# Value product on f16 high and low parts of probabilities and values from batch 4 on

### What is the reference?

```python
Q, K, V = proj(Wq), proj(Wk), proj(Wv)          # x: (8, 256, 512), 16 heads
att = softmax((Q @ K.T / sqrt(16) + b) * m + (1 - m) * -1e30)
y = (att @ V) -> (8, 256, 512)                  # channels as rows again
gate, up = y @ Wg.T, y @ Wu.T                   # 512 -> 4096
out = (gelu_tanh(gate) * up) @ Wd.T             # 4096 -> 512
return x + out
```

### What does the change do?

For batches 4 to 7 the exponentials go to a buffer of two (p_new), one for each half of a key tile. GpSimd casts such a half to f16 (the high part), and VectorE subtracts the high part from it and writes the difference as f16 (the low part), one score step later in its queue. Both parts lie in a ring of three key tiles. The values are written as f16 too, high part by ScalarE, low part by VectorE; the ones that sum the probabilities, and zeros, are set in the high rows by GpSimd once. A step of the value product is twelve f16 matmuls in place of four f32 ones: high by high, value high by probability low, value low by probability high, on the same four column groups and into the same bank. Batches 0 to 3 keep f32.

```diff
+HALVED = 4
...
         p_exp = big[:, :].rearrange("p (k e i q) -> p k e i q", k=TT, e=2, i=2)
+        p_new = big[:, 0:2048].rearrange("p (n e q) -> p n e q", n=2, e=2)
+        p_half = big[:, 2048:8192].bitcast(f16).rearrange("p (s c e i q) -> p s c e i q", s=3, c=2, e=2, i=2)
...
         v_rows = wide[:, 2 * stack:2 * stack + 2 * v_words].bitcast(f32).rearrange(
-            "p (k h d) -> p k h d", k=TT, h=NHEAD)
+            "p (u n d) -> p u n d", u=2, n=TT * UNIT_HEADS)
+        v_half = wide[:, 2 * stack:2 * stack + 2 * v_words].rearrange(
+            "p (u n c d) -> p u n c d", u=2, n=TT * UNIT_HEADS, c=2)
...
+        def v_at(g, e, i, k):
+
+            h = head_of(g, e, i)
+            return h // UNIT_HEADS, UNIT_HEADS * k + h % UNIT_HEADS
...
+        def half_slot(b, g, k):
+
+            return (4 * (4 * (b - HALVED) + g) + k) % 3
...
+            def p_high(b, g, k, i):
+
+                kk = 4 * (4 * b + g) + k
+                pool.wait_ge(av_done, kk - 2)
+                wait_apart(pool, pool_spare, exp_done, 2 * kk + i + 1)
+                nc.gpsimd.tensor_copy(p_half[:, half_slot(b, g, k), 0, :, i], p_new[:, i]).then_inc(p_hi_s, 1)
+
+            def clear_v(u):
+
+                wait_apart(pool, pool_spare, av_done, 16 * (HALVED - 1) + 8 * u + 8)
+                nc.gpsimd.memset(v_slice(u)[:, :, 0, DH:32], 0.0).then_inc(v_cleared, 1)
+                wait_apart(pool, pool_spare, v_cleared, u + 1)
+                nc.gpsimd.memset(v_slice(u)[:, :, 0, DH:DH + 1], 1.0 / Y_SCALE).then_inc(v_summed, 1)
...
+                elif step[0] == "S" and b >= HALVED:
+                    p_high(b, g, int(step[1]), int(step[2]))
+                elif step in ("V0h", "V1h") and b + 1 - int(step[1]) == HALVED:
+                    clear_v(int(step[1]))
...
-                nc.scalar.activation(v_rows[:, :, u * UNIT_HEADS:(u + 1) * UNIT_HEADS, 0:DH],
-                                     p_misc.rearrange("p (k h d) -> p k h d", k=TT, h=UNIT_HEADS),
+                if b >= HALVED:
+                    nc.scalar.activation(v_slice(u)[:, :, 0, 0:DH],
+                                         p_misc.rearrange("p (n d) -> p n d", d=DH),
+                                         ACT.Copy, scale=scale).then_inc(v_hi_s, 1)
+                    return
+                nc.scalar.activation(v_rows[:, u, :, 0:DH], p_misc.rearrange("p (n d) -> p n d", d=DH),
                                      ACT.Copy, scale=scale).then_inc(v_ready, 1)
...
                     bank = score_bank(b, i)
+                    if b >= HALVED:
+                        n = 8 * (q - 4 * HALVED) + 2 * k + i
+                        wait_from(act, p_lo_s, n - 1)
+                        nc.scalar.activation(p_new[:, i], psum[:, bank:bank + 2, :], ACT.Exp,
+                                             scale=SCORE_SCALE).then_inc(exp_done, 1)
+                        continue
...
+            def p_low(b, g, k, i):
+
+                kk = 4 * (4 * b + g) + k
+                dve.wait_ge(p_hi_s, 2 * (kk - 16 * HALVED) + i + 1)
+                dve.wait_ge(av_done, kk - 2)
+                slot = p_half[:, half_slot(b, g, k), :, :, i]
+                nc.vector.tensor_tensor(slot[:, 1], p_new[:, i], slot[:, 0], ALU.subtract).then_inc(p_lo_s, 1)
+
+            def v_low(b, u):
+
+                dve.wait_ge(v_hi_s, 2 * (b - HALVED) + u + 1)
+                nc.vector.scalar_tensor_tensor(out=v_slice(u)[:, :, 1, 0:DH],
+                                               in0=p_misc.rearrange("p (n d) -> p n d", d=DH),
+                                               scalar=1.0 / W_SCALE, in1=v_slice(u)[:, :, 0, 0:DH],
+                                               op0=ALU.mult, op1=ALU.subtract).then_inc(v_ready, 1)
+
+            late = None
             for kind, b, g, step, arg in schedule():
+                if kind == "attention" and (step[0] == "S" and b >= HALVED or (b, step) == (B, "A2")):
+                    if late:
+                        p_low(*late)
+                    late = (b, g, int(step[1]), int(step[2])) if step[0] == "S" else None
...
+                elif step in ("V0h", "V1h") and b + 1 - int(step[1]) >= HALVED:
+                    v_low(b + 1 - int(step[1]), int(step[1]))
...
+            def product_v_halves(b, g, k):
+
+                q = 4 * b + g
+                pe.wait_ge(p_lo_s, 8 * (q - 4 * HALVED) + 2 * k + 2)
+                if k == 0:
+                    pe.wait_ge(v_ready, 2 * b + g // 2 + 1)
+                    pe.wait_ge(v_summed, g // 2 + 1)
+                    wait_from(pe, y_norm, q)
+                for n, (c, d) in enumerate(((0, 0), (0, 1), (1, 0))):
+                    for e in range(2):
+                        for i in range(2):
+                            r = 64 * e + 32 * i
+                            last = nc.tensor.matmul(p_av[r:r + 32, :], v_half[:, *v_at(g, e, i, k), c, :],
+                                                    p_half[:, half_slot(b, g, k), d, e, i, :],
+                                                    start=(k == 0 and n == 0), stop=(k == TT - 1 and n == 2))
+                last.then_inc(av_done, 1)
+
             def product_v(b, g, k):
 
                 q = 4 * b + g
+                if b >= HALVED:
+                    product_v_halves(b, g, k)
+                    return
...
-                        last = nc.tensor.matmul(p_av[r:r + 32, :], v_rows[:, k, head_of(g, e, i), :],
+                        last = nc.tensor.matmul(p_av[r:r + 32, :], v_rows[:, *v_at(g, e, i, k), :],
```

More of the change, by code:

```diff
@@ L168, in build @@
         v_ready = sem("v_ready")
+        v_hi_s = sem("v_hi_s")
+        v_cleared = sem("v_cleared")
+        v_summed = sem("v_summed")
+        p_hi_s = sem("p_hi_s")
+        p_lo_s = sem("p_lo_s")
         qk_out = [sem("qk_out0"), sem("qk_out1")]
@@ L336, in wait_apart, with v_slice @@
             eng.reg_mov(spare, 0)
+        def half_slot(b, g, k):
+            return (4 * (4 * (b - HALVED) + g) + k) % 3
+        def v_slice(u):
+            return v_half[:, u]
         def group_free(eng, n):
```

### What did one profiled run look like?

One profiled execution on the slowest core, in us unless ns is written; L12 is line 12 of the kernel. 1 busy time (PEld: TensorE's weight loads), 2 busy tenths in 40 slices (PEclk: granted clock), 3 DMA queues, 4 the chain that ended last, 5 costly groups with the idle time before them and its releaser, 6 DMA issues.

```text
span 1466.5 us, 18840 instructions
## 1 busy us (share of the span) xinstructions
PE 1406.4 (96%) x7376; PEld 553.6 (38%) x7376; DVE 662.5 (45%) x857; ACT 750.4 (51%) x856; POOL 304.7 (21%) x242
## 2 busy tenths in 40 slices
PE   4788899999999999999999999999999999999999
PEld 1222233334333343343333343343433344444444
DVE  5677776777767733433343334344342111111111
ACT  1455576677666666555556655555666621111110
POOL 3011133444334421110111121011111111111110
PEclk8788899999999999999999999999999999999999
DMA  3421424533344225322123224330122224232220
GB/s 104 113 73 42 139 73 140 167 138 109 129 142 146 106 105 195 112 97 87 65 79 118 87 87 132 99 132 34 81 87 86 87 86 144 88 145 112 86 87 29
DMA packets 51146, 152.93 MB, mean 104 GB/s; under 512 B 7777, under 2 KB 21217, under 8 KB 51057
## 3 DMA queue, kind: packets, MB, share of 16 engines
q1 hardware_dynamic: 48463, 150.52, 29.8%
q10 hardware_dynamic: 2593, 1.20, 0.3%
HBM read 113.66 MB, written 37.77 MB: 103 GB/s over the span
## 4 chain that ended last, share of the span: by engine, by line
PE 85%; DVE 4%; ACT 3%; issue 3%; DMA 2%; ACTq 2%; POOL 2%; SPq 0%; DVEq 0%; POOLq 0%
PE psum L932 14%; PE psum L933 13%; PE psum L934 13%; PE psum L980 8%; PE psum L902 8%; PE psum L982 8%; PE psum L981 8%; PE psum L888 4%; PE psum L854 4%; PE psum L832 3%; ACTq L412 1%; PE psum L842 1%; POOL dq_w L419 1%; DVE maxima L728 1%; DVE w_ring L433 1%
## 5 line engine op out<-in xcount | busy, mean ns | idle before, releaser
L660 ACT ACTIVATE big<-psum 128x1024 f32<-128x1024 f32 x256 | 260.4, 1024 | 278.7 <-PE psum L888 273.3
L932 PE MATMUL psum<-y_hi,w_ring 128*128 128x512 f16 x1024 | 389.6, 380 | 0.0
L933 PE MATMUL psum<-y_lo,w_ring 128*128 128x512 f16 x1024 | 388.1, 379 | 0.0
L934 PE MATMUL psum<-y_hi,w_ring 128*128 128x512 f16 x1024 | 388.1, 379 | 0.0
L552 POOL TENSOR_TENSOR in_lo<-inter,in_hi 128x512 f16<-128x512 f32 x128 | 149.7, 1170 | 913.1 <-ACT in_hi L642 913.1
L728 DVE TENSOR_REDUCE maxima<-psum 128x2 f32<-128x1024 f32 x192 | 233.9, 1223 | 222.7 <-PE psum L854 222.6
L768 DVE SCALAR_TENSOR_TENSOR inter<-psum,gelu 128x512 f32<-128x512 f32 x128 | 88.4, 690 | 253.9 <-PE psum L934 244.1
L980 PE MATMUL psum<-w_ring,in_hi 128*128 128x512 f16 x512 | 194.5, 380 | 3.9 <-ACT gelu L635 3.9
L982 PE MATMUL psum<-w_ring,in_lo 128*128 128x512 f16 x512 | 194.0, 379 | 0.0
L981 PE MATMUL psum<-w_ring,in_hi 128*128 128x512 f16 x512 | 194.0, 379 | 0.0
L778 DVE SCALAR_TENSOR_TENSOR acc<-psum,acc 128x512 f32<-128x512 f32 x128 | 88.3, 691 | 227.0 <-PE psum L982 226.1
(11 more groups left out here) (70 smaller groups left out, 906.2 us busy)
## 6 DMA issues: line engine op xcount, KB each, us to landing
w_ring<-w_parts SPq DMA_DIRECT2D x96, 768.0 KB, 6.9
w_parts<-w_ring SPq DMA_DIRECT2D x32, 768.0 KB, 4.2
dq_scales<-scales SPq DMA_DIRECT2D x32, 384.0 KB
qk_parts<-wide SPq DMA_DIRECT2D x62, 128.0 KB
wide<-qk_parts SPq DMA_DIRECT2D x62, 128.0 KB
small<-x SPq DMA_DIRECT2D x8, 512.0 KB, 4.8
acc<-x SPq DMA_DIRECT2D x4, 1024.0 KB, 7.2
out<-acc SPq DMA_DIRECT2D x16, 256.0 KB, 5.8
```

Source lines behind the costliest of these rows:

```text
L660: nc.scalar.activation(p_exp[:, k, :, i], psum[:, bank:bank + 2, :], ACT.Exp, scale=SCORE_SCALE).then_inc(exp_done, 1)
L932: nc.tensor.matmul(dst, w[:, 0, k % 2, cols], hi, start=(k == 0), stop=False)
L933: nc.tensor.matmul(dst, w[:, 0, k % 2, cols], lo, start=False, stop=False)
L934: return nc.tensor.matmul(dst, w[:, 1, k % 2, cols], hi, start=False, stop=(k == TT - 1))
```

### How long did it take before?

| | |
|---|---|
| time, median of 3 runs | 1469.43 us (1468.28 to 1470.05) |
| profiled execution, time | 1468.29 us |
| profiled execution, span | 1466.5 us |
| TensorE matmul busy | 1406.4 us, 96% |
| VectorE, ScalarE, GpSimd busy | 662.5 us, 750.4 us, 304.7 us |
| value product (L902), TensorE busy | 140.8 us in 1024 records |
| exponentials (L660), ScalarE busy | 260.4 us in 256 |
| share of TensorE in the chain that ended last | 85% |

### Did it help?

Change in run time: -1.0%.

The changed kernel takes 1454.01 us, median of 4 runs (1453.0 to 1458.95); the kernel before, run beside it, 1469.7 us. The ratio is 0.9896, with a 95% interval of 0.987 to 0.9921, that is 12 to 19 us less: faster by about one per cent, clear of the noise. The forecast was 1458 us, range 1454.5 to 1467.

The account below looks back on a forecast made before the run. The prediction took TensorE to bound the changed stretch: 1469.4 us, less 12 us for shorter value product steps, plus 1 us for VectorE's queue, gave 1458.4, stated as 1458 us, range 1454.5 to 1467 us.

Parts of the forecast that it names:

- The bound: In the stretch where the change acts, TensorE sets the pace; one key tile of value product costs it 1.00 us.
- The saving of a step: Value product on TensorE: three f16 passes replace four f32 passes, 0.21 us saved per key tile, 13.6 us over 64.
- the same 0.15 us of start: Each value product step on TensorE: some 0.15 us of switching and start-up, taken as equal for f32 and f16.
- a deduction for twelve instructions that may not overlap as well as eight: Value product on TensorE: twelve shorter instructions may overlap less well than eight long ones, so 12 us counted, not 13.6.
- The queue of VectorE: Low part mostly fills VectorE's idle time before maxima; 1 us allowed for late inter products and a late freed up bank.
- The added work: 128 pieces of 128x1024 each: about 1.5 us a piece for GpSimd's cast, up to 1.4 us for VectorE's pass.
- The slow case: Low part waits in VectorE's queue; 64 units of two middle chunks lose 0.4 us each, 26 us, 1483 us; slower: 0.13.

### Why was the prediction right in its direction and too small in its size?

The time fell because one of four passes of TensorE was taken out of each of 64 steps of the value product (a step multiplies one key tile's probabilities by the values), in a stretch where nothing but TensorE sets the pace: it was busy there without a gap, at a granted clock of 1.00, before and after. A step took 1.00 us before and 0.76 us after; from the first changed step to the last the kernel took 656.85 us before and 642.08 us after, 0.234 us less for each of 63 steps, and the rest of the program did not change. With a fourth f16 product put back a step took 0.98 us and the stretch 655.67 us, so the f32 product had the price of four f16 passes and a little more.

- **The bound.** That TensorE bounds this stretch, and that a step saved there is saved in the end, was right. The part behind the last step took 274.6 us in both.
- **The saving of a step.** Forecast: three passes of 0.213 us and the same 0.15 us of start, so 0.21 us saved, 13.6 us in all. Measured: 0.234 us, 15.0 us in all. The pass is 0.216 us, by the kernel with four products (the rows that the forecast named show 0.22 us, not 0.213). The rest is 0.02 us a step by which sixteen f16 matmuls were shorter than the eight f32 records. If an f32 pass also takes 0.216 us, the fixed part is about 0.14 us with f32 against 0.12 us with f16, and not the same; no run separates the pass from the start in the f32 step.
- **The step that failed: a deduction for twelve instructions that may not overlap as well as eight.** It took 1.6 us off the saving of 13.6 us, with no row behind it. Twelve matmuls ran in 0.83 us, and with sixteen the extra pass cost 0.216 us, no more than a full matmul. No such loss exists here.
- **The queue of VectorE.** One us was allowed for inter products that come late. Measured: nothing. With the split of the probabilities (120 of its 128 pieces) added to the kernel of before, f32 product kept, the stretch stayed at 656.85 us; with the split of the probabilities left out of the changed kernel it stayed at 642.08 us. The added work was estimated at up to 1.4 us a piece on VectorE and 1.5 us on GpSimd; it took 1.50 and 1.14 us on average from 700 to 1000 us. On VectorE it lies mostly in the idle time before the maxima, which fell there from 94.0 to 24.1 us.
- **The sum.** 1.4 us of saving too little, 1.6 us for overlap and 1.0 us for the queue make 4.0 us: the forecast of 1458 us should have been 1454.4, and 1454.01 was measured, just under the lower end of 1454.5. That the time fell on this side of the end is chance, as runs of the changed kernel lie between 1453.0 and 1458.95 us; that the saving was forecast too small is not, as the two traces differ by 14.8 us against the 11 us forecast. The allowances were added to the middle of the forecast; as risks they belonged in the range.
- **The slow case,** VectorE waiting in its queue for the exponential and the cast and then freeing the up bank late, at 1483 us, did not come to pass, and the reason is the delay of one score step: VectorE waited 2.8 us for casts in all. With the subtraction queued in its own score step it waited 349.7 us, and the kernel took 1585.67 us. The mechanism is real, but its place and its size were misjudged: TensorE waited 71.5 us for the maxima, whose bank pair came free late, and only 6.4 us for inter products; the lower clock that followed on its waits cost some 34 us more.

### What carries over to other kernels?

Where TensorE never waits, count the passes it has to stream: three f16 products in place of an f32 product of four passes save one pass a step, and the split of the operands cost nothing here, as it fit in the idle time of engines that are not the bound. Queue such helper work one step after the work it depends on, so that an engine with an in-order queue finds its inputs ready; here the same subtraction cost nothing one step late, and queued at once it made the stretch 124 us longer. To measure a gain of one per cent, compare the distance between two marks of the changed stretch in two traces rather than two times.

### What was not expected of the hardware?

VectorE's subtraction of 128x1024 (L838) takes 1.21 us when it starts while GpSimd rests, and longer by nearly the rest of GpSimd's operation when it starts within one: 81 of the 128 in the changed kernel took 1.21 to 1.22 us, the other 47 took 1.35 to 2.54 us. Timelines of VectorE and of GpSimd in the changed kernel:

```profile
1095.59 1.22 DVE L838 TENSOR_TENSOR big<-big 128x1024 f16<-128x1024 f32 x1
...
1097.85 2.04 DVE L838 TENSOR_TENSOR big<-big 128x1024 f16<-128x1024 f32 x1
...
1111.16 1.35 DVE L838 TENSOR_TENSOR big<-big 128x1024 f16<-128x1024 f32 x1
```

```profile
1097.67 1.15 POOL L589 TENSOR_TENSOR in_lo<-inter,in_hi 128x512 f16<-128x512 f32 x1
...
1110.28 1.16 POOL L589 TENSOR_TENSOR in_lo<-inter,in_hi 128x512 f16<-128x512 f32 x1
1111.38 1.39 POOL L562 CAST y_hi<-y_f 128x256 f16<-128x256 f32 x1
```

At 1097.85 us the subtraction starts 0.18 us into a GpSimd operation of 1.15 us and takes 2.04 us. At 1111.16 us it starts when GpSimd's operation has 0.28 us left, and takes 1.35 us. At 1111.38 us it is the other way round: GpSimd's cast of 256 columns, 0.40 us before the change, starts behind a subtraction and takes 1.39 us. Neither engine is the bound, so it costs no time here.

The Trainium skill, page "SBUF — State Buffer", section "Who interferes with whom", says that a VectorE instruction with two inputs in SBUF and a GpSimd instruction that reads SBUF hold each other up, the later one waiting. The trace agrees: 2.04 against 1.22 us, and 1.39 against 0.40 us.
